# State-space kernel: ten single tiles of states, LayerNorm rows on ScalarE, output rows added by identity products, rows loaded early

### What is the reference?

```python
# x (4096 x 256), adj (4096 x 4096), all float32
a = adj + eye;  d = a.sum(1) ** -0.5
x = x + relu(((d[:, None] * a * d) @ layernorm(x)) @ W.T + b)
h = layernorm(x) @ W_fc1.T + b_fc1
u, z = split(h @ W_in.T)                       # 1024 channels each
u = silu(causal_conv4(u) + conv_b)
dt, B, C = split(u @ W_xproj.T)                # 32, 16, 16
delta = softplus(dt @ W_dt.T + b_dt);  A = -exp(A_log)
h_t = exp(delta_t * A) * h_{t-1} + (delta_t * u_t) * B_t     # 16 states per channel
y_t = sum_s h_t[s] * C_t[s] + u_t * D
x = x + (y * silu(z)) @ W_out.T @ W_fc2.T + b_fc2
```

### What does the change do?

The states go into ten single tiles, used in turn: eight in the old place, one in the last of four tiles of `adj_all`, one at the end of `xw_r`; the adjacency ring shrinks from 8 to 6 slots. The scan waits at q = 2 of each step. The second LayerNorm's rows are formed by ACT as x1 * rstd + shift for all chunks but the first, with the shift (-mean * rstd) made by POOL. The residual rows in `xo` are added in PSUM by a product with the identity; ACT copies the sums to `xo`, where VectorE added them before. In the setup SyncE loads winT and bfc1 and then the rows, the other constants go by ACT's queue; PE's bias products wait for the first two alone; VectorE's constants come after its setup loop. Some positions in the lists move.

```diff
-ADJ_SLOTS = 8
+ADJ_SLOTS = 6
+H_EIGHT = 8
+H_SLOTS = 10
-XLN_AT = [1, 2]
+XLN_AT = [3, 4]
-Z_HIGH_AT = [86, 94, 96, 98]
+Z_HIGH_AT = [88, 95, 97, 99]
-X1_AT = [60, 61, 62, 122, 123, 124]
+X1_AT = [63, 64, 65, 122, 123, 124]
-LN_AT = [2, 3]
+LN_AT = [3, 4, 5, 6]
...
+        hbuf = [h8[:, b, :] for b in range(H_EIGHT)] + [adj_all[:, SETUP_SLOTS - 1, :], big2[:, 6144 - T:6144]]
...
+        FIRST = [
+            (bfc1, t["bfc1"]),
+            (winT, t["winT"].rearrange("(m p) e -> p m e", p=P)),
+        ]
         # SyncE
-            for dst, src in CONSTS:
-                sp.dma_start(dst, src).then_inc(const_landed, 16)
-            sp.wait_ge(pool_const, 4)
-            for dst, src in PADDED:
-                sp.dma_start(dst, src).then_inc(const_landed, 16)
+            for dst, src in FIRST:
+                sp.dma_start(dst, src).then_inc(first_landed, 16)
         # POOL, rstd_of
                 pool.wait_ge(var_ready, c + 1)
+                nc.gpsimd.tensor_tensor(shift[:], mhalf[:], mv[:, :, 0], ALU.mult)
                 nc.gpsimd.tensor_tensor(rstd[:], mv[:, :, 1], mhalf[:], ALU.pow).then_inc(rstd_ready, 1)
+                pool.wait_ge(rstd_ready, 3 * c + 1)
+                nc.gpsimd.tensor_tensor(shift[:], shift[:], rstd[:], ALU.mult).then_inc(rstd_ready, 1)
+                pool.wait_ge(rstd_ready, 3 * c + 2)
+                nc.gpsimd.tensor_tensor(shift[:], shift[:], shift[:], ALU.add).then_inc(rstd_ready, 1)
         # ACT
+            for dst, src in CONSTS:
+                act.dma_start(dst, src).then_inc(const_landed, 16)
+            act.wait_ge(pool_const, 4)
+            for dst, src in PADDED:
+                act.dma_start(dst, src).then_inc(const_landed, 16)
...
+            def xln(k, b):
+                act.wait_ge(rstd_ready, 3 * (k + 1))
+                nc.scalar.activation(xin[:, b, :], x1[:, b, :], ACT.Identity, bias=shift[:, b:b + 1],
+                                     scale=rstd[:, b:b + 1]).then_inc(xln_ready, 1)
...
+            def rows_out(k, h, use):
+                act.wait_ge(d_full, use + 1)
+                nc.scalar.activation(xo[:, bass.ds(k % 2, 1), 2 * h:2 * h + 2, :].rearrange("p o b c -> p (o b c)"), bank_d[0][:],
+                                     ACT.Copy).then_inc(d_free, 1)
...
+                p = (k * UNITS + (g * NS + s) * G) % H_SLOTS
+                for q, n in {6: [(0, 2), (2, 1), (3, 1)], 8: [(0, 1), (1, 1), (2, 2)]}.get(p, [(0, G)]):
...
+                        if y == OUT_AT[g][h] + 3 and not (g and first):
+                            rows_out(k - g, h, d_use(k, g, TB + h, first, last))
         # PE
-            pe.wait_ge(const_landed, CONST_ALL)
-            pe.wait_ge(pool_const, 6)
+            pe.wait_ge(first_landed, 16 * len(FIRST))
...
+                if half == 0:
+                    nc.tensor.matmul(dst[:, (b % 2) * C:(b % 2 + 1) * C], ident[:],
+                                     xo[:, bass.ds(k % 2, 1), b, :].rearrange("p o c -> p (o c)"), start=True, stop=False)
         # VectorE
-                if q == 0:
-                    if unit or not first:
-                        dve.wait_ge(t_full, k * UNITS + (g * NS + s) * TB)
-                    dve.wait_ge(saved, (k + 1) * (NG * NS) + g * NS + s - 1)
+                if q == H_SLOTS % G and tile >= H_SLOTS:
+                    dve.wait_ge(t_full, tile - H_SLOTS + 2 * TB)
+                    dve.wait_ge(saved, (tile - H_SLOTS) // G + 1 + NG * NS)
...
-                            add_out(k - g, h)
+                            d.next()
...
-                if x in LN_AT:
-                    xln(k + 1, LN_AT.index(x))
```

More of the change, by code:

```diff
@@ L83 @@
 Z_LOW_AT = [22, 30, 40, 50]
-Z_HIGH_AT = [86, 94, 96, 98]
+Z_HIGH_AT = [88, 95, 97, 99]
 SKIP_AT = [[78, 85, 110, 117], [14, 21, 32, 42]]
-DBC_AT = [90, 90, 91, 91, 92, 92, 93, 94]
+DBC_AT = [90, 91, 91, 92, 92, 93, 93, 94]
 C_AT = 101
 DT_LOW_AT = [102, 105, 108, 111]
-GNN_AT = [3, 4, 5, 7, 7, 11, 11, 13, 19, 19, 25, 28, 28, 29, 31, 33, 33, 34, 36, 38, 39, 39, 41, 43, 43, 44, 46, 48, 49, 49, 51, 52,
-          58, 58, 59, 61, 62, 64, 64, 66, 66, 69, 71, 72, 73, 73, 75, 75, 76, 81, 81, 82, 83, 100, 103, 104, 106, 107, 109, 109, 112,
-          113, 114, 115]
+GNN_AT = [3, 4, 5, 7, 7, 11, 11, 18, 19, 26, 28, 29, 29, 31, 33, 33, 34, 36, 38, 39, 39, 41, 43, 43, 44, 46, 48, 49, 49, 51, 52, 54,
+          60, 62, 62, 64, 65, 66, 67, 69, 71, 72, 73, 73, 75, 75, 76, 81, 82, 101, 103, 103, 104, 106, 106, 107, 109, 109, 111,
+          112, 113, 114, 114, 115]
 assert len(GNN_AT) == NV and GNN_AT[NJ] > GNN_AT[NJ - 1] + 5
@@ L116 @@
 TAPS_AT = [max(IN_AT[i] + 12, CONV_AT[i - 1] + 5 if i else 0) for i in range(CT)]
-ADJ_AT = [4, 4, 4, 6, 6, 8, 8, 8] + [x + 6 for x in GNN_AT[:NV - ADJ_SLOTS]]
+ADJ_AT = [4, 4, 4, 6, 8, 8] + [x + 6 for x in GNN_AT[:NV - ADJ_SLOTS]]
 def a_uses(last):
@@ L217, in build @@
         dinv = sb("dinv", NJ)
-        adj_r = sb("adj_r", ADJ_SLOTS, HALF)
-        adj0 = adj_r[:].rearrange("p (b u) t -> p b (u t)", b=SETUP_SLOTS)
+        adj_all = sb("adj_all", SETUP_SLOTS, T)
+        adj_r = adj_all[:].rearrange("p b (u t) -> p (b u) t", u=2)
+        adj0 = adj_all[:]
         xin = sb("xin", TB, C)
@@ L226, in build @@
         rstd = sb("rstd", TB)
+        shift = sb("shift", TB)
         xlnT = sb("xlnT", 2 * FT, T)
@@ L239, in build @@
         u = big[:, 0:4096].rearrange("p (i t) -> p i t", t=T)
-        hbuf = big[:, 4096:8192].rearrange("p (b q t) -> p b q t", b=2, t=T)
+        h8 = big[:, 4096:8192].rearrange("p (b t) -> p b t", t=T)
         zs = big[:, 8192:10240].rearrange("p (q t) -> p q t", t=T)
@@ L244, in build @@
         delta = big2[:, 0:4096].rearrange("p (i t) -> p i t", t=T)
-        xw_r = big2[:, 4096:6144].rearrange("p (b c) -> p b c", c=C)
+        xw_r = big2[:, 4096:4096 + ADJ_SLOTS * C].rearrange("p (b c) -> p b c", c=C)
         drive = big2[:, 6144:8192].rearrange("p (b t) -> p b t", t=T)
+        hbuf = [h8[:, b, :] for b in range(H_EIGHT)] + [adj_all[:, SETUP_SLOTS - 1, :], big2[:, 6144 - T:6144]]
         winT = big[:, 0:8192].rearrange("p (m e) -> p m e", m=KT)
@@ L273, in build @@
         bank_g01 = [[bank_g, decay[DEC_SLOTS - 1]], bank_t]
+        first_landed = sem("first_landed")
         const_landed = sem("const_landed")
@@ L332, in build @@
         block = ctx.enter_context(nc.Block())
+        FIRST = [
+            (bfc1, t["bfc1"]),
+            (winT, t["winT"].rearrange("(m p) e -> p m e", p=P)),
+        ]
         CONSTS = [
-            (winT, t["winT"].rearrange("(m p) e -> p m e", p=P)),
             (wfc1, t["wfc1"].rearrange("(m p) f -> p m f", p=P)),
-            (bfc1, t["bfc1"]),
             (gnn_w, t["gnn_w"].rearrange("(f p) o -> p f o", p=P)),
@@ L381, in load_adj @@
                 h, j = v // NJ, v % NJ
-                s = v % ADJ_SLOTS
+                s = ((c - 2) * NV + v) % ADJ_SLOTS
                 sp.wait_ge(adj_free, (c - 2) * NV + v + 1)
@@ L716, in save_state @@
                 act.wait_ge(scanned, k * UNITS + (g * NS + s + 1) * G + SCAN_FREE)
-                nc.scalar.activation(state[:, s, g * G:(g + 1) * G], hbuf[:, s % 2, :, T - 1],
-                                     ACT.Copy).then_inc(saved, 1)
+                p = (k * UNITS + (g * NS + s) * G) % H_SLOTS
+                for q, n in {6: [(0, 2), (2, 1), (3, 1)], 8: [(0, 1), (1, 1), (2, 2)]}.get(p, [(0, G)]):
+                    b = (p + q) % H_SLOTS
+                    ends = h8[:, b:b + n, T - 1] if b < H_EIGHT else hbuf[b][:, T - 1:T]
+                    op = nc.scalar.activation(state[:, s, g * G + q:g * G + q + n], ends, ACT.Copy)
+                op.then_inc(saved, 1)
             def beside(k, x, first, last, pre):
                 y = x - ACT_LAG
+                for g in range(NG):
+                    for h in range(TB // 2):
+                        if y == OUT_AT[g][h] + 3 and not (g and first):
+                            rows_out(k - g, h, d_use(k, g, TB + h, first, last))
                 if y in DT_HIGH_AT:
@@ L746, in beside @@
                     return
+                if x in LN_AT:
+                    xln(k + 1, LN_AT.index(x))
                 if y in XLN_AT:
@@ L839, in _ @@
             chunk(NCH - 1, last=True)
+            for h in range(TB // 2):
+                rows_out(NCH - 1, h, d_use(NCH - 1, 0, D_GROUP - 1, False, True) + TB + h + 1)
         @block.tensor
@@ L869, in _ @@
             mm.then_inc(a_full, 1)
+            pe.wait_ge(const_landed, CONST_ALL)
+            pe.wait_ge(pool_const, 6)
             def fold_out(i):
@@ L927, in gnn_product @@
                 h, j = v // NJ, v % NJ
-                s = v % ADJ_SLOTS
-                pe.wait_ge(adj_landed[s], ((k - 2) * (NV // ADJ_SLOTS) + v // ADJ_SLOTS + 1) * 32)
+                s = ((k - 2) * NV + v) % ADJ_SLOTS
+                pe.wait_ge(adj_landed[s], (((k - 2) * NV + v) // ADJ_SLOTS + 1) * 32)
                 if j == 0:
@@ L1026, in turn_h @@
                 for q in range(G):
```

(41 more changed lines are left out.)

### What did one profiled run look like?

How to read it: one execution, slowest core, us unless ns; L and a number is a source line. 1 busy time by engine, 2 the same in 40 slices (tenths; PEclk the granted TensorE clock), 3 DMA queues, 4 the chain that set the end, 5 groups by cost and what they waited for, 6 DMA issues and landing times. The chain is left out here.

```text
span 2372.3 us, 31216 instructions
## 1 busy us (share of the span) xinstructions
PE 1916.2 (81%) x9224; PEld 1290.9 (54%) x9224; DVE 2204.7 (93%) x2548; ACT 1284.8 (54%) x2284; POOL 1672.8 (71%) x1395
## 2 busy tenths in 40 slices
PE   6998968887898879886988698878988677767676
PEld 5777625554556456554655465545655444445444
DVE  5678449999999999999999999999999999999997
ACT  0212257656665756565755566566657465656442
POOL 1111158878787879787977888787878797788773
PEclk9999989998899979997999799998999787967576
DMA  8999516761577146733674257615771144111110
GB/s 321 390 415 412 196 39 187 195 175 46 156 217 205 46 129 191 213 90 98 171 211 130 82 160 205 176 49 156 209 209 50 42 106 120 54 36 45 36 35 11
DMA packets 229703, 356.57 MB, mean 150 GB/s; under 512 B 27024, under 2 KB 147472, under 8 KB 224944
## 3 DMA queue, kind: packets, MB, share of 16 engines
q1 hardware_dynamic: 215584, 335.62, 46.7%
q10 hardware_dynamic: 13968, 19.16, 2.4%
HBM read 331.33 MB, written 23.34 MB: 150 GB/s over the span
## 5 line engine op out<-in xcount | busy, mean ns | idle before, releaser
L504 POOL TENSOR_TENSOR big<-big,bcast 128x512 f32<-128x512 f32 x1024 | 1296.4, 1277 | 377.7 <-DVE big L1263 376.4
L1263 DVE TENSOR_TENSOR_SCAN big<-decay,state,big 128x512 f32<-128x512 f32 x1024 | 1307.8, 1277 | 38.3 <-POOL big L504 24.2
L711 ACT ACTIVATE decay<-big,amat 128x512 f32<-128x512 f32 x1024 | 707.5, 691 | 798.6 <-DVE big L1263 789.2
L1027 PE MATMUL bank_t<-ident,big 128*128 128x128 f32 x4096 | 736.3, 309 | 378.9 <-DVE yT L1273 363.3
L1027 PEld LDWEIGHTS bank_t<-ident,big 128*128 128x128 f32 x4096 | 509.9, 155 | 821.1 <-DVE yT L1273 539.7
L1273 DVE SCALAR_TENSOR_TENSOR yT<-bank_t,ccol,yT 128x512 f32<-128x512 f32 x1024 | 746.6, 729 | 1.4 <-PE bank_t L1027 1.2
L934 PE MATMUL bank_g<-big,adj_r 128*128 128x256 f32 x1536 | 391.0, 388 | 0.0
L934 PEld LDWEIGHTS bank_g<-big,adj_r 128*128 128x128 f32 x1536 | 279.3, 194 | 50.1 <-issue 22.9
L961 PE MATMUL bank_a<-xlnT,win_c 128*128 128x512 f32 x512 | 273.2, 620 | 11.2 <-ACT big L641 10.4
L494 POOL TENSOR_TENSOR big<-big,th 128x512 f32<-128x512 f32 x128 | 163.4, 1277 | 31.0 <-ACT th L645 28.5
L466 POOL TENSOR_TENSOR ud<-ud,mhalf 128x1 f32<-128x1 f32 x32 | 17.6, 549 | 222.5 <-DVE ud L1200 222.5
(11 more groups left out here) (111 smaller groups left out, 1586.3 us busy)
## 6 DMA issues: line engine op xcount, KB each, us to landing
big<-in_adj SPq DMA_DIRECT2D x32, 2048.0 KB, 9.0
bcast<-b_scratch SPq DMA_DIRECT2D x256, 256.0 KB, 3.6
taps<-pre_scratch SPq DMA_DIRECT2D x224, 256.0 KB, 5.2
adj_r<-in_adjT SPq DMA_DIRECT2D x384, 128.0 KB, 3.2
big<-xw_scratch SPq DMA_DIRECT2D x384, 128.0 KB, 3.6
pre_scratch<-upre ACTq DMA_DIRECT2D x56, 256.0 KB, 5.9
adj_r<-in_adjT SPq DMA_DIRECT2D x32, 256.0 KB, 8.3
taps<-in_adjT SPq DMA_DIRECT2D x32, 256.0 KB, 8.9
```

Source lines behind the costliest of these rows:

```text
L504: nc.gpsimd.tensor_tensor(drive[:, unit % DRV_SLOTS, :], du[:, g * G + q, :], bcast[:, s % B_SLOTS, :], ALU.mult).then_inc(drive_ready, 1)
L711: nc.scalar.activation(decay[unit % DEC_SLOTS][:], delta[:, g * G + q, :], ACT.Exp, scale=amat[:, g * G + q, s:s + 1]).then_inc(decay_read ...
L1027: mm = nc.tensor.transpose(bank_t[b % T_BANKS][:, q * P:(q + 1) * P], hbuf[:, s % 2, q, b * P:(b + 1) * P], ident[:])
L1263: nc.vector.tensor_tensor_scan(hbuf[:, s % 2, q, :], decay[unit % DEC_SLOTS][:], drive[:, unit % DRV_SLOTS, :], state[:, s, g * G + q:g * ...
```

### How fast was the old version?

| what | value |
|---|---|
| median of 3 runs | 2378.16 us (2374.92 to 2378.9) |
| the profiled execution | 2374.14 us, span 2372.3 us |
| busy share: PE, DVE, ACT, POOL | 81%, 93%, 54%, 71% |
| 100 to 200 us: PE, DVE busy; DMA | 90.7, 80.5 us; 415 GB/s |
| 320 to 380 us: DVE busy | 36.4 us |
| 380 to 500 us: DVE busy | 119.9 us |
| 500 to 1750 us: DVE busy | 1241.0 us; in each 250 us PE 210, ACT 153, POOL 202 to 203 |
| 1750 to 2250 us: DVE busy | 494.4 us |
| 2250 to 2372 us: DVE busy | 104.2 us |

### Did it help?

Change in run time: -1.6%.

| | before | after |
|---|---|---|
| median | 2377.32 us (4 runs) | 2338.53 us (4 runs, 2335.29 to 2341.05) |
| ratio to before | | 0.9839, 95% interval 0.9827 to 0.9851 |
| the profiled execution | 2374.14 us, span 2372.3 us | 2339.03 us, span 2337.2 us |

The kernel became 38.8 us faster, inside the stated range and 7.5 us short of the likeliest time.

The account below looks back on a forecast made before the run. VectorE was taken to set the pace from about 345 us on. 2378 us less 36 (moved pieces), 10 (slots) and 5 (setup), plus 4 (costs), gave 2331 us; range 2310 to 2350 us in 8 of 10 cases.

Parts of the forecast that it names:

- VectorE bounds the chunks: From about 345 us on VectorE sets the pace, busy 248 of 250 us; work taken off shortens chunks almost by its length.
- The moved pieces count with their length less 0.08 us: In the chunks, 28 LayerNorm rows at 0.645 us and 30 output adds at 0.61 us: 18 + 18 = 36 us gained.
- the feared delay of 110 us: Rival: each of 58 moved pieces holds ACT, next decay about 1.9 us late, kernel about 2440 us; slower given 0.05.
- Ten slots free 10 us of waits: In the chunks, scans wait 13.6 us for old tiles' transposes; ten single slots gain 10 us of that.
- Costs of 4 us: 64 identity products, POOL's three small operations per chunk and ACT waiting for output products amid its decays add 4 us.
- The setup gains 5 us: With only winT and bfc1 ahead, PE's bias products start near 14 us instead of 19.2 us: 5 us gained.
- fits into VectorE's wait for PE: In the setup, VectorE's late constants fit into its wait for PE; no separate time was counted.

### Why was the prediction close in the chunks and wrong in the setup?

The main cause: VectorE's queue sets the pace of the chunks, and the change took two kinds of pieces and a wait off it. With LayerNorm rows, output adds and eight state tiles put back together, and the rest of the change kept, the kernel took 2389.0 us instead of 2338.5 us. These three parts are worth 50.4 us; the rest of the change, measured so, loses 11.8 us against the kernel before (ratio 1.0045, interval 1.0030 to 1.0061).

**VectorE bounds the chunks: right.** In each 250 us between 500 and 1750 us it is busy 249.6 us after the change, 248.2 before, and a chunk became 6.2 us shorter (252.6 to 246.4 us).

**The moved pieces count with their length less 0.08 us: right to about 10%, for the LayerNorm rows in part by luck.** Priced at 18 us each, the LayerNorm rows gave 16.0 us and the adds 16.5 us when each was put back alone. In a steady chunk a LayerNorm row is worth 0.60 us (forecast 0.645) and an add 0.63 us (forecast 0.61). The forecast took the LayerNorm rows at 0.73 us, a mean that mixes in four short rows of the setup; the 28 rows in the chunks took 770 ns before the change. So the rule would have given 0.69 us for these, 0.09 us too much. On ACT the copy of a pair of output rows takes 580 ns; ACT went from 152 to 154 us busy in each 250 us to 161 to 164 us, and no scan of the changed kernel waits for a decay, so the feared delay of 110 us did not come.

**Ten slots free 10 us of waits: too low.** With eight tiles put back alone the kernel took 23.5 us more, 19.9 us of it between the first and the last add-up by its trace. In the changed kernel all 13.6 us of the scans' old waits for transposes are gone, not 10. With the other two parts in place the scans on eight tiles also waited longer than before (18.1 us); with the other two undone as well it was 15.7 us. This fits that a less loaded VectorE comes round to an old tile sooner, which no run tests by itself.

**Costs of 4 us: too low.** The tail behind the last add-up grew by 2.5 us, with identity products and copies in it; the scans' idle time for POOL grew by 3.3 us and that of the add-ups for transposes by 3.3 us, over the whole kernel. Together these are 9.1 us. Which edit causes which of them was not tested.

**The setup gains 5 us: wrong; this step failed.** It held that PE, with only winT and bfc1 ahead of it, would start near 14 us and so end the setup 5 us earlier. PE did start its bias products at 15.5 instead of 19.2 us. But the change also put the other constants on ACT's queue, where they move beside the rows that SyncE loads, and PE needs them as soon as the bias products end, at 43 us. The step counted nothing for the time at which they land; the last one landed at 52.5 us, and PE waited 9.5 us. PE's products of the setup's 32 steps, which come next, began 5.0 us later than before and ended 6.7 us later. With the other constants on SyncE's queue ahead of the rows, and the bias products still early, the products of the steps began at 47.5 instead of 58.3 us, VectorE's first add-up came at 351.9 instead of 361.8 us, and the kernel took 2329.4 us, 9.2 us less than the changed one (ratios to before 0.9797 and 0.9839, intervals apart). With the constants there and the bias products late, as before the change, it took 2334.6 us: the early start itself is worth about the 5 us of the forecast (5.2 us between the medians, whose intervals just overlap), and the place of the constants took more than that away. These two runs also had VectorE's own work on constants ahead of its setup loop; in the changed kernel it comes behind the loop and fits into VectorE's wait for PE, as forecast, with 9.1 us of that wait left.

The sum: 46 us less 4 us of costs for the chunks and the tail, against 42.5 us in the traces (45.0 less 2.5). That these agree so well is partly luck: the moved pieces gave 32.5 us where 36 were counted, the slots 19.9 us where 10 were, and the costs came to about 9 us where 4 were. In the setup 5 us gained were forecast, and 7.4 us were lost. This error is 12 us, the whole miss by the profiled executions (35.1 us gained of the 47 forecast; by the medians it is 38.8 us), though runs of one setup differ by some 4 us.

### What carries over to other kernels?

Where one engine is busy 99% of a stage, as VectorE here, a piece moved off it can be worth most of its length, as long as the engine that takes it still delivers in time: 0.60 us for a record of 0.77 us and 0.63 us for one of 0.69 us. Here ACT took all of them and no scan came to wait for a decay. Look at every buffer ring anew after such a move: with eight tiles the scans' waits grew from 13.6 to 18.1 us. When a load is brought forward, follow what it overtakes: the last small constant behind it may be what the next stage waits for, as PE did here for 9.5 us.

### What did the runs show of the hardware that was not expected?

- Two queues that load together passed nearly equal numbers of packets, not of bytes: 3040 packets with 1.55 MB against 3011 with 17.30 MB between 2 and 53 us; a 128 KB constant issued at 18.9 us landed 33.6 us later. Before, in one queue ahead of the rows, the same load was issued at 13.5 us and had landed at 19.2 us.
- ACT's queue was also held in issuing: that one load occupied it for 14.05 us (1.86 us on SyncE's queue before the change), and ACT's first table load came at 33.0 us instead of 1.3 us. Why the issue took so long stays open.
- A LayerNorm row on VectorE takes 408 ns in the setup, where POOL waits, and 770 ns in the mean of the 28 of the kernel before that lie in the chunks, beside POOL's drives. That POOL causes this was not tested.
- The same setup, unedited, took PE from 208.2 to 212.3 us in different kernels' runs, so a change of a few microseconds there needs more than one trace.
